# Router's matrix applied to the residual, scatter 14 tiles behind, and both attentions' beginnings reordered

### What is the reference?

```python
x = x + xattn(layernorm(x), ctx, Wq, bq, Wk, bk, Wv, bv, Wo, bo)   # 16 heads of 8
x = x + moe0(layernorm(x))          # 8 experts, 2 per token, limited capacity
x = x + attn(layernorm(x), ctx, ctx)                               # no matrices
x = x + moe1(x)                     # layernorm with gamma and beta, 8 experts, 1 per token

def moe0(h):
    logits = h @ router_weight.T                 # h is layernorm of the residual
    probs, selected = top_k(softmax(logits), 2)  # normalized over the two
    # rows go to their experts' regions; those over the capacity, least weight first, drop out
    y = (pre(h) * silu(gate(h))) @ post          # 128 -> 512 -> 128
    return weighted sum of a token's two rows of y
```

### What does the change do?

The setup keeps the constants, the four square matrices and their transposes; TensorE waits there for the four matrices (`w_in`) alone. Everything else of it (the clearing of `vb` and `km[1]`, the router's matrices, the bias of the output, `lgb`) moves into slots of the first attention before its first tile, on buffers that are free there; `km[0]` is cleared by GpSimd. The router's matrix is applied to the transposed residual `res`, five tiles behind (HT), and not to the normalized row, ten behind; VectorE then makes the logits as product * rstd + shift * wsum, where wsum holds the column sums of the matrix. The logits and the choice come earlier (LG, RT), the scatter is 14 tiles behind, and the loop has two slots fewer. In the second attention the normalized tiles come one slot later (XN 8 to 7), so that in a slot the copy of the queries is ahead of the next group's first tile, and y has three buffers, all loaded ahead.

```diff
@@ setup
 @block.gpsimd
+        nc.gpsimd.memset(made.ones[:, :], 1.0).then_inc(const_sem, 1)
+        for half in range(2):
+            nc.gpsimd.memset(km[0][:, half * HP // 2:(half + 1) * HP // 2, :], 0.0).then_inc(km_zeroed, 1)
 @block.tensor
-        pe.wait_ge(in_sem, 16 * 12)
+        pe.wait_ge(w_in, 16 * 4)
...
@@ attention0
-    RES, N2, HT, LG = -4, -9, -10, -3
-    RT, SCAT = -4, -18
+    RES, N2, HT, LG = -4, -9, -5, -2
+    RT, SCAT = -3, -14
-    FIRST, LAST = -AHEAD * QUAD, TILES - SCAT + 1
+    FIRST, LAST = -AHEAD * QUAD, TILES + 17
 vector, point(s, where):
+            g = quad_at(s, 3, LG)
+            par = None if g is None else (g + 1) % 2
+            if g is not None and where == 4:
+                dve.wait_ge(norm_steps, (g + 6) * NORM)
+                if g == 0:
+                    dve.wait_ge(made.lgb_set, 2)
+                at_least(dve, lg_ready, g)
+                nc.vector.tensor_tensor(shift_lg[:, :, :], shift[par][:, 1, :].unsqueeze(2).broadcast_to([P, QUAD, E]),
+                                        c.wsum[:, :].unsqueeze(1).broadcast_to([P, QUAD, E]), ALU.mult).then_inc(lg_shift_ready, 1)
+            if g is not None and where == 6:
+                dve.wait_ge(lg_shift_ready, g + 1)
+                dve.wait_ge(lq_ready, g + 1)
+                at_least(dve, picked, g * PICKS)
+                nc.vector.tensor_tensor(lq[:, :, :], scaled_lg[:, :, :], shift_lg[:, :, :], ALU.add).then_inc(lg_ready, 1)
 vector, slots:
+            if s in (-12, -11):
+                nc.vector.memset(vb[s + 12][:, :, :, :, :], 0.0).then_inc(made.vb_set, 1)
+            if s == -10:
...
+            if s in (-9, -8):
+                half = s + 9
+                nc.vector.memset(km[1][:, half * HP // 2:(half + 1) * HP // 2, :], 0.0).then_inc(made.km_zeroed, 1)
+            if s == -7:
...
-                    nc.vector.tensor_copy(lq[:, :, :], dbl.rearrange("p (t e) -> p t e", t=QUAD)[:, :, 0:E]).then_inc(lq_ready, 1)
+                    nc.vector.tensor_tensor(scaled_lg[:, :, :], dbl.rearrange("p (t e) -> p t e", t=QUAD)[:, :, 0:E],
+                                            rstd[(g + 1) % 2][:, 1, :].unsqueeze(2).broadcast_to([P, QUAD, E]), ALU.mult).then_inc(lq_ready, 1)
 scalar, before the slots:
-        act.wait_ge(made.scaled, 4)
-        act.wait_ge(made.halves, 4)
 tensor, before the slots:
-        pe.wait_ge(made.consts, 10)
-        pe.wait_ge(made.scaled, 4)
-        pe.wait_ge(made.rep_set, 1)
-        pe.wait_ge(made.lgb_set, 1)
-        pe.wait_ge(made.bias, 2)
+        pe.wait_ge(made.w4_ready, 1)
 tensor, slots:
-                    pe.wait_ge(h_ready, n + 1)
-                    ins_ = nc.tensor.transpose(da[:, 3, :], rows[g % RR][:, j, 0, 0:D], c.ident[:, :])
+                    pe.wait_ge(res_ready, n + 1)
+                    ins_ = nc.tensor.transpose(da[:, 3, :], res[g % 2][:, j, :], c.ident[:, :])
@@ attention1
-    LOAD, YS, ST, XN = 5, 15, 14, 8
+    LOAD, YS, ST, XN = 5, 15, 14, 7
-    HEAD = 2 * QUAD
+    HEAD, YR = 2 * QUAD, 3
-    yq = kit.ring(2, "yq", [P, QUAD, TOPK, D])
+    yq = kit.ring(YR, "yq", [P, QUAD, TOPK, D])
         load_y(0)
         load_y(1)
+        load_y(2)
```

More of the change, by code:

```diff
@@ L133, in setup @@
 def setup(nc, block, kit, c, ins):
[L136 to L141, removed]
-    wps = kit.ps("wps", [P, 4, D])
[L143 to L154, removed]
+    km = c.km
+    made = Held()
+    made.square = square = kit.sb("square", [P, 4, D])
+    made.routers = routers = kit.sb("routers", [E, 2, D])
+    made.bv = bv = kit.sb("bv", [P, 1])
+    made.bv_all, made.wr_rep, made.ones = kit.sb("bv_all", [P, P]), kit.sb("wr_rep", [P, 4, 32]), kit.sb("ones", [P, P])
+    wps = kit.ps("wps", [P, 4, D])
+    w_in, in_sem = kit.sem("w_in"), kit.sem("loaded")
+    const_sem, id_sem, half_sem = kit.sem("consts"), kit.sem("ident"), kit.sem("halves_done")
+    tr_sem, w4_ready, cleared, km_zeroed, zero_set = (kit.sem(n) for n in ("transposed", "w4_ready", "cleared", "km_zeroed", "zero_set"))
+    made.consts, made.halves, made.loaded, made.w4_ready = const_sem, half_sem, in_sem, w4_ready
+    made.cleared, made.km_zeroed = cleared, km_zeroed
+    made.vb_set, made.spread, made.routers_turned, made.wr_ready, made.rep_set = (
+        kit.sem(n) for n in ("vb_set", "spread", "routers_turned", "wr_ready", "rep_set"))
+    made.products, made.lgb_set, made.bias, made.scaled = (kit.sem(n) for n in ("products", "lgb_set", "bias", "scaled"))
     @block.sync
@@ L157, in _ @@
         for n, w in enumerate(("L0_xattn_Wq", "L0_xattn_Wk", "L0_xattn_Wv", "L0_xattn_Wo")):
-            sp.dma_start(square[:, n, :], ins[w]).then_inc(in_sem, 16)
+            sp.dma_start(square[:, n, :], ins[w]).then_inc(w_in, 16)
     @block.gpsimd
@@ L201, in _ @@
             nc.tensor.transpose(wps[:, n, :], square[:, n, :], c.ident[:, :]).then_inc(tr_sem, 1)
[L202 to L209, removed]
     @block.vector
     def _(dve):
[L213 to L227, removed]
+        nc.vector.memset(c.wr[:, :, :], 0.0).then_inc(cleared, 1)
+        nc.vector.memset(made.wr_rep[:, :, :], 0.0).then_inc(cleared, 1)
     @block.scalar
@@ L235, in _ @@
         nc.scalar.dma_start(c.bo[:, :], ins["L0_xattn_bo"].rearrange("(o n) -> o n", o=1).broadcast_to([P, D])).then_inc(in_sem, 16)
[L236 to L253, removed]
+        act.wait_ge(tr_sem, 4)
+        nc.scalar.copy(c.w4[:, :, :], wps[:, :, :]).then_inc(w4_ready, 1)
     return made
@@ L285, in attention0 @@
     lgs = kit.sb("lgs", [P, P])
-    lq = kit.sb("lq", [P, QUAD, E])
+    lq, scaled_lg, shift_lg = (kit.sb(n, [P, QUAD, E]) for n in ("lq", "scaled_lg", "shift_lg"))
     same, key = kit.sb("same", [P, QUAD, E]), kit.sb("key", [P, QUAD, E])
@@ L322, in attention0 @@
     picked, mask_ready, spots_ready, dest_ready = (kit.sem(n) for n in ("picked", "mask_ready", "spots_ready", "dest_ready"))
-    coded = kit.sem("coded")
+    coded, lg_shift_ready, lg_ready = kit.sem("coded"), kit.sem("lg_shift_ready"), kit.sem("lg_ready")
     km_first = kit.sem("km_first")
@@ L382, in _ @@
                 if g == 0:
+                    sp.wait_ge(made.km_zeroed, 2)
+                if g == 1:
                     sp.wait_ge(made.km_zeroed, 4)
@@ L410, in _ @@
                 pool.wait_ge(kt_ready, 1)
-                pool.wait_ge(made.km_zeroed, 4)
+                pool.wait_ge(made.km_zeroed, 2)
                 for h in range(HEADS // 2, HEADS):
@@ L416, in _ @@
             if n == 0:
-                pool.wait_ge(made.bias, 2)
+                pool.wait_ge(made.bias, 1)
             if has(n):
@@ L444, in _ @@
                         at_least(pool, h_ready, (g2 - 1) * QUAD)
+                        at_least(pool, lg_shift_ready, g2 - 1)
+                        at_least(pool, lq_ready, g2 - 1)
                     par = g1 % 2
@@ L455, in pick @@
             at_least(dve, picked, g * PICKS + stage - (stage >= 12))
+            if stage == 0:
+                dve.wait_ge(lg_ready, g + 1)
             wide = [P, QUAD, E]
@@ L502, in _ @@
         nc.vector.memset(mask[:, :, :], 0.0).then_inc(ones_set, 1)
-        dve.wait_ge(made.consts, 10)
-        nc.vector.tensor_copy(spots[1][:, QUAD, :], c.region[:, :]).then_inc(ones_set, 1)
         for s in range(FIRST, LAST):
+            if s in (-12, -11):
+                nc.vector.memset(vb[s + 12][:, :, :, :, :], 0.0).then_inc(made.vb_set, 1)
+            if s == -10:
+                dve.wait_ge(made.vb_set, 2)
+                dve.wait_ge(made.halves, 4)
+                for par in range(2):
+                    nc.vector.tensor_copy(vb[par][:, :, :, :, 2 * HD:2 * HD + 2].rearrange("p t b h k -> p (t b h) k"),
+                                          c.halves[:, :].unsqueeze(1).broadcast_to([P, QUAD * 2 * HP, 2])).then_inc(made.vb_set, 1)
+            if s in (-9, -8):
+                half = s + 9
+                nc.vector.memset(km[1][:, half * HP // 2:(half + 1) * HP // 2, :], 0.0).then_inc(made.km_zeroed, 1)
+            if s == -7:
+                dve.wait_ge(made.consts, 11)
+                nc.vector.tensor_copy(spots[1][:, QUAD, :], c.region[:, :]).then_inc(ones_set, 1)
+                dve.wait_ge(made.loaded, 16 * 8)
+                nc.vector.tensor_copy(made.bv_all[:, :], made.bv[:, :].broadcast_to([P, P])).then_inc(made.spread, 1)
+            if s == -2:
+                dve.wait_ge(made.products, 1)
+                nc.vector.tensor_tensor(c.bo[:, :], c.bo[:, :], sc[1][:, 0:2, :].rearrange("p a b -> p (a b)"), ALU.add).then_inc(made.bias, 1)
             n = s + 1
@@ L545, in _ @@
                 if g is not None:
-                    at_least(dve, picked, g * PICKS)
-                    nc.vector.tensor_copy(lq[:, :, :], dbl.rearrange("p (t e) -> p t e", t=QUAD)[:, :, 0:E]).then_inc(lq_ready, 1)
+                    at_least(dve, lg_ready, g)
+                    nc.vector.tensor_tensor(scaled_lg[:, :, :], dbl.rearrange("p (t e) -> p t e", t=QUAD)[:, :, 0:E],
```

(66 more changed lines are left out.)

### What did one profiled run look like?

The page is one execution under the profiler, slowest core; times in us unless marked ns, Lnnn a source line. Parts: engine busy times, 40 slices in busy tenths (PEclk is TensorE's granted clock), DMA queues, the critical chain, the costliest instruction groups (busy, mean ns, idle before and its releaser), DMA issues. The chain is left out here.

```text
span 1232.3 us, 29930 instructions
## 1 busy us (share of the span) xinstructions
PE 1013.3 (82%) x9736; PEld 702.7 (57%) x9736; DVE 828.6 (67%) x2386; ACT 811.0 (66%) x1553; POOL 689.0 (56%) x1013
## 2 busy tenths in 40 slices
PE   3899899999974099999999998962999999995466
PEld 2466555655552078888888886740555555552145
DVE  4677888887875156665566555455999999984800
ACT  5788888888763056666666664632889899984032
POOL 4112556565567436666766675566567677433463
PEclk9999999999995589999999998985999999997579
DMA  4464646554536836666766665434345555322320
GB/s 104 120 176 115 193 127 189 146 177 133 145 119 224 310 122 217 225 204 211 232 219 220 207 220 181 152 92 119 102 116 153 152 144 139 95 72 92 123 75 28
DMA packets 157784, 190.68 MB, mean 155 GB/s; under 512 B 17137, under 2 KB 124308, under 8 KB 152640
## 3 DMA queue, kind: packets, MB, share of 16 engines
q1 hardware_dynamic: 146112, 168.57, 45.6%
q0 software_dynamic: 10624, 20.15, 5.1%
q10 hardware_dynamic: 896, 0.08, 0.1%
HBM read 122.32 MB, written 55.66 MB: 144 GB/s over the span
## 5 line engine op out<-in xcount | busy, mean ns | idle before, releaser
L1531 POOL DMA_INDIRECT y<-ex_ys,ex_xe x156 | 153.9, 987 | 130.0 <-ACT ex_ys L1567 91.0
L1612 DVE TENSOR_TENSOR ex_h<-ex_up,ex_sg 128x512 f32<-128x512 f32 x156 | 104.2, 687 | 152.1 <-ACT ex_sg L1580 152.1
L432 POOL DMA_INDIRECT xe<-at_rows,at_dest x128 | 127.0, 992 | 52.3 <-issue 30.3
L1580 ACT ACTIVATE ex_sg<-ex_gp 128x512 f32<-128x512 f32 x156 | 93.6, 601 | 83.9 <-PE ex_up L1886 83.8
L1556 ACT CAST ex_hh<-ex_h 128x512 fp32r<-128x512 f32 x156 | 95.6, 618 | 44.0 <-DVE ex_h L1612 44.0
L1542 POOL TENSOR_TENSOR ex_hl<-ex_h,ex_hh 128x512 fp32r<-128x512 f32 x78 | 99.7, 1313 | 27.6 <-ACT ex_hh L1556 26.5
L1164 PE MATMUL at_sc<-held_km,at_qt 64*64 64x512 f32 x512 | 97.5, 634 | 19.0 <-DVE at_pr L1032 13.1
L613 ACT ACTIVATE at_pr<-at_pr 128x1024 f32<-128x1024 f32 x64 | 68.4, 1069 | 53.0 <-DVE at_pr L521 52.9
L1174 PEld LDWEIGHTS at_pp<-held_ident,at_pr 128*128 128x128 f32 x512 | 55.6, 142 | 67.3 <-ACT at_pr L1103 67.3
L714 PE MATMUL at_sc<-held_km,at_qt 64*64 64x512 f32 x512 | 80.0, 620 | 10.3 <-DVE at_pr L521 8.0
L724 PEld LDWEIGHTS at_pp<-held_ident,at_pr 128*128 128x128 f32 x512 | 54.8, 140 | 59.0 <-ACT at_pr L613 46.0
(11 more groups left out here) (321 smaller groups left out, 2813.5 us busy)
## 6 DMA issues: line engine op xcount, KB each, us to landing
ex_wg<-w SPq DMA_DIRECT2D x39, 1024.0 KB, 5.5
ex_wo<-w SPq DMA_DIRECT2D x39, 512.0 KB, 3.7
w<-at_wout SPq DMA_DIRECT2D x24, 512.0 KB
ex_xe<-xe SPq DMA_DIRECT2D x39, 258.0 KB, 3.6
at_vd<-at_vq SPq DMA_DIRECT2D x64, 128.0 KB
at_vd<-in_ctx SPq DMA_DIRECT2D x32, 256.0 KB, 4.9
at_yq<-y SPq DMA_DIRECT2D x16, 512.0 KB, 4.9
rows<-at_rows SPq DMA_DIRECT2D x16, 512.0 KB, 3.0
```

Of the source, the lines that this page charges most:

```text
L432: nc.gpsimd.indirect_dma_start(xe_d, bass.IndirectOffsetOnAxis(ap=dest[g % 2][:, k, j:j + 1].bitcast(U32), axis=0), rows[g % RR][:, j, k, ...
L1531: nc.gpsimd.indirect_dma_start(y_d, bass.IndirectOffsetOnAxis(ap=xe[n % R][:, j, D:].bitcast(U32), axis=0), ys[n % 2][:, j, :], None, boun ...
L1580: nc.scalar.activation(sg[f % 2][:, :], gp[f % 2][:, :], ACT.Silu).then_inc(silu_done, 1)
L1612: tt(h[n % 2][:, f, :], up[f % 2][:, :], sg[f % 2][:, :], ALU.mult).then_inc(h_done, 1)
```

### What were the times without the change?

| what | value |
|---|---|
| time, median of 3 | 1232.49 us (1230.05 to 1236.01) |
| profiled execution | 1234.0 us |
| its span | 1232.3 us |
| busy: PE, DVE, ACT, POOL | 82%, 67%, 66%, 56% |
| SyncE asks for the first tiles of x | 2.70 us |
| first score matmul of the first attention | 32.44 us |
| PE, DVE, ACT busy, 150 to 200 us | 45.55, 40.19, 43.83 of 50 us |
| granted clock, 360 to 380 and 380 to 400 us | 0.76, 0.50 |
| scatters from 408.46 us on | 1.27 us apart |
| transposed queries end, second attention | 846.89 us |

### Faster or slower?

The changed kernel takes 1228.2 us (median of 18 runs, 1224.78 to 1230.12), the kernel before 1234.04 us over as many. The profiled execution has a span of 1227.6 us (before 1232.3).

The account below looks back on a forecast made before the run. The change was taken to act in three places where one core waits for a chain of small steps, with little in between. Sum: 1232.5 - 4.5 - 7 - 0.5 + 2 = 1222.5 us, range 1213 to 1231 us.

Parts of the forecast that it names:

- its largest step: End of the first attention: earlier scatters let the experts' first rows be asked for sooner, 7 us gained.
- the largest term: The 7 us taken off for the earlier request for the experts' rows at the end of the first attention.
- The beginning: Kernel start: VectorE freed at once, TensorE with the square matrices; statistics near 8 us, everything up to first scores 4 to 5 us earlier.
- The handover to the experts: End of the first attention: 5.8 us of the scatters' gain come through, 7 us with help from earlier pieces of weights.
- the scatters' 10.2 us: End of the first attention: 4 tiles less delay leave 8 fewer back-to-back scatters, 1.27 us apart, 10.2 us.
- The chain of SyncE: End of the first attention: fill, table, weights end at 417.85 us, hang on pieces of weights, move perhaps 1 to 2 us.
- VectorE's additions: First attention: two more small operations in each of 16 groups, 6 us of VectorE work, counted as 2 us lost.
- The feared 0.3 us a slot: First attention's loop: additions and scatters nearer their inputs lengthen every slot, 19 us more, 1241 us; slower by over 0.5%: 0.07.
- The second attention: Its start: earlier copy of the queries worth nearly nothing, third buffer for y gives 0.5 to 1 us.
- the earlier copy of the queries: Start of the second attention: worth nearly nothing, as GpSimd's weighted sums hold VectorE's first maximum until 857.08 us.

### Why was the prediction right, and where its largest step failed?

**The main cause.** The kernel is 6.4 us faster chiefly because of the new beginning: with the beginning alone it took 1228.75 us against 1235.33 us, ratio 0.9959, 5.1 us. The router's part alone (matrix on the residual, scatter 14 tiles behind) took 1234.37 us against 1235.5 us, ratio 0.9995, nothing that can be measured. The direction, "faster", and the range of 1213 to 1231 us held for 1228.2 us; the single figure of 1222.5 us promised 10 us where 6.4 came. That the miss is no larger is in part luck: the largest term gave less than half, and 1.6 us came back in a stage that the sum didn't have. Why the router's part is worth nothing: in its profile it shortens the handover to the experts by 2.4 us, and the first attention ends 2.8 us later, in part by chance.

**The beginning, expected 4 to 5 us: right, somewhat small.** The step was that TensorE and VectorE wait for a transfer that their first work doesn't need, so that the whole chain moves forward. The statistics started at 6.25 us instead of 13.06 (8 was expected), the first scores 5.64 us earlier. The shift is lasting where nothing else is changed: with the beginning alone, tile 6 and tile 63 both came 5.0 us earlier, and the end of the profiled span 5.3 us.

**The handover to the experts, expected 7 us: this is the step that failed; it gave 2.5 to 3.** It said that of the scatters' 10.2 us those 5.8 come through by which the request for the rows stood behind SyncE's chain, and 1 to 2 more because the pieces of weights end earlier. Counted from VectorE's maximum of tile 63, the last tile of the first attention, so that neither the beginning nor the loop nor the clock before it counts, the profiles show (in us):

| kernel | to the request for the rows | from there to TensorE | sum |
|---|---|---|---|
| before | 67.72 | 6.80 | 74.52 |
| beginning alone | 67.71 | 7.33 | 75.04 |
| router's part alone | 63.40 | 8.70 | 72.10 |
| changed | 62.91 | 9.15 | 72.06 |
| before, rows' loads ahead | 66.31 | 2.69 | 69.00 |
| beginning alone, rows' loads ahead | 66.49 | 2.74 | 69.23 |
| changed, rows' loads ahead | 59.24 | 5.90 | 65.14 |

The scatters were right: so counted, the last one comes 10.7 us earlier. The chain of SyncE was right, too: its first load of weights comes 1.0 us earlier. But the request comes only 4.8 us earlier and not 7: SyncE reads three registers between its last issue of weights and the request, and its wait for the scatters was only 3.8 of the 5.8 us; none of it is left. And the sum ended at the request and took the landing as fixed. The rows were on the way for 9.15 us instead of 6.80, behind the 4.6 MB of weights that SyncE had asked for just ahead (413 GB/s, a DMA share of 1.01, no engine at work; before, 408 GB/s and 1.02). TensorE started 0.7 us after the third load of weights had landed, before as after (429.7 and 430.45 us, 424.6 and 425.35 us): already in the kernel before it was that load and not the request that set the start. So 2.5 us are left, 3.0 against the beginning alone. Counted from the span's start even less is seen: TensorE's work for the experts starts 5.10 us earlier with the whole change and 4.45 us with the new beginning alone, 0.65 us apart, since the first attention ends 2.3 us later with the router's part.

With the rows' loads ahead of the second and third load of weights the same changed kernel took 1219.37 us (ratio 0.9887), the kernel before 1230.83 us (0.9967), the beginning alone 1223.64 us (0.9904). With that order the earlier scatter shortens the handover by 3.9 to 4.1 us: the order of the loads withheld 1 to 1.5 us of its worth, and the 7 us were not there in either order. The Trainium skill, in "DMA: Bandwidth & Descriptors", section "Queues, rings and completion order", says that a DMA engine takes the descriptors of one ring in ring order; the trace agrees, with 9.15 us for rows behind three loads of weights and 5.90 us behind one.

**VectorE's additions, expected to cost 2 us: not contradicted, and not isolated.** Between the maxima of tile 6 and tile 63 the first attention takes 1.2 to 1.7 us longer than before in all four kernels that have the router's part (1.48 us in the changed one; 1.22 us where it stands alone), and 0.0 and 0.1 us longer in the two that have the new beginning without it. But the kernel before with the rows' loads ahead, whose first attention is unchanged, took 1.15 us longer too, with a fall of the clock on the way, so one profile of each kernel doesn't settle a size of this order. The logits' operations take 7.8 us in all instead of 2.2 (means of 0.17, 0.14 and 0.18 us, 16 times, instead of one of 0.14), 5.6 us more and close to the 6 of the sum. The loss isn't spread evenly over the groups, though: 0.6 to 1.1 us of it are there by tile 21. Whether the operations or the earlier routing cause it was not separated. The feared 0.3 us a slot, 19 us in all, did not come.

**A loss that was not in the sum.** In the profiled execution the changed kernel loses 1.7 us at tile 5. TensorE had waited 2.18 us for the first raw weights (1.70 us before); then its granted clock was 0.50, the lower level of 1.2 GHz, for 3.4 us from 47.6 us. The kernel with the rows first has the same code up to there; it waited 0.81 us, kept the full clock and reached that tile 2.9 us earlier (49.36 and 52.28 us). The length of this wait differs by chance: in three profiles of kernels with the same code up to there it was 0.81, 2.18 and 3.11 us. The Trainium skill tells this pattern in "TensorE: Matmul & The Clock Gate", section "HAM oscillation — how this bites in real kernels": a wait for a DMA drops the engine to half rate, and the work behind it starts slow. The trace agrees, with the 2.18 us of waiting and the clock of 0.50 behind it; behind waits of 0.81 us and, in the kernel before, 1.70 us the clock stayed full.

**The second attention, expected 0.5 to 1 us: it gives nothing.** The step that the earlier copy of the queries is worth nearly nothing was right: they were copied 9.6 us earlier, the first maximum moved only 0.35 us more than the request for y (5.46 and 5.11 us). What was missed is that the one-slot delay of the normalized tiles, or the third buffer, costs 2.4 us in the loop of that attention (257.75 us for 64 tiles, 255.38 us with both undone; which of the two was not separated). In the whole time it doesn't show: with the second attention of before the kernel has the ratio 0.9955 to the 0.9948 with its changes, and the intervals overlap.

### What carries over to other kernels?

When a gate is opened earlier, follow the transfer behind it up to its landing, not only up to its request: look at the DMA share and GB/s between the two, and at what was put in the same queue just ahead. If that is data which is needed later, the order of the loads can be worth more than the gate; here exchanging them gave 7.5 us on top of the change's 6.4 and 4.1 us where the gate was still late. And where an opening wait names a transfer that the first work doesn't use, split it first: here 5.3 of 6.6 us reached the end. And to judge one part of a change, compare with the other parts alone: of the 7.45 us by which the request moved, 4.98 came without the router's part.

### What did the runs show of the hardware?

- A load of 258 KB took 9.15 us from request to use with three loads of weights ahead of it, 5.90 us with one, and 2.7 us when that one had landed 0.5 us before the request (426.88 - 424.19 us). Its median in the profile of before is 3.6 us.
- For the first 3.4 us after a wait of 2.18 us the granted clock was 0.50, and four transposes took 1.08 us instead of 0.63. The same code with a wait of 0.81 us kept 1.00. Over all eight profiles the clock fell within 1.1 us of this wait's end where it took 2.05 to 3.11 us (five kernels), and did not where it took 0.81 to 1.70 us (three).
- In the last stage the granted clock came back 3.6 us later (1184.4 and not 1180.8 us) in the changed kernel with the second attention of before, which reached the stage 2 us earlier, and both ended at 1227.6 us. Gains ahead of a stage that begins at the lower clock needn't reach its end.
- The stage between the second attention and the last experts, whose code is the same in all kernels, took 1.6 us less (33.7 us instead of 35.3, from its first VectorE operation to its copy of the strips) in the four kernels with the router's part. VectorE has two waits of 0.9 us for TensorE there in the four kernels without the router's part, and none in these. Why was not tried.
